# FFN eviction of a packed 4-bit gate/up projection: the four group sums split between ScalarE and VectorE into two tiles

### What does this kernel compute?

```python
def dequant_gptq(qweight, scales, zeros, groupsize):
    q = qweight[k // PACK, :] >> (k % PACK * 4)[:, None] & 15
    z = zeros[:, n // PACK] >> (n % PACK * 4)[None, :] & 15
    s = scales.astype(jnp.float32)
    zp = (z.astype(jnp.float32) + 1.0) * s
    g = k // groupsize
    return q.astype(jnp.float32) * s[g] - zp[g]
...
gate = x2 @ Wg                      # x2 [2048, 512], Wg and Wu [512, 1376]
up = x2 @ Wu
inter = gate * jax.nn.sigmoid(gate) * up
out = (inter @ Wd).astype(jnp.float16)
...
x = _layernorm(x + _L0_ffn_ref(x, ...), axis=-1)
```

### What does the change do?

Banks 0 and 1 are now both evicted by ScalarE, bank 0 into the gate (or up) tile and bank 1 into a new tile `half`. VectorE adds bank 2 to the first and bank 3 to the second, and a new plain addition (`whole_sum`) sums the two tiles. VectorE's order is interleaved so that no operation reads what the one right before it wrote: the unpacking is cut into `nibbles` and `less_zeros` with other work in between and without its `settle` wait, and the product of gate and up of slab s is made in slab s + 1. TensorE's down projections are all two slabs behind and stand at the same places in every slab, also at a quarter's beginning. The copies of the finished output banks (`y_half`) and the layer norms move to slabs 1 and 2, and 2 to 5, of the next quarter.

```diff
+    half = [sb(ffn, f"half{i}", [P, QUARTER]) for i in range(2)]
...
             for k in range(KT):
                 if m == 0 and kind == 0:
                     pe.wait_ge(sem("x1T"), 4 * q + 4)
-                elif k == 0:
-                    pe.wait_ge(sem("y_act"), v)
+                elif k < 2:
+                    pe.wait_ge(sem("y_act"), 2 * v - 1 + k)
                 else:
-                    pe.wait_ge(sem("y_dve"), 3 * (v - 1) + k)
+                    pe.wait_ge(sem("y_dve"), 2 * v - 3 + k)
...
         for q in range(4):
             for m in range(FM):
                 s = q * FM + m
-                late = s - 1 if m == 0 else s - 2
                 if q and m == 0:
                     for t in range(4 * q, 4 * q + 4):
                         x1_transpose(t)
+                products(s, 0)
+                if s >= 2:
                     down(s - 2, 0)
+                products(s, 1)
+                if s >= 2:
                     down(s - 2, 1)
-                products(s, 0)
-                if late >= 0 and not (q and m == 1) and not (q == 0 and m < 2):
-                    down(late, 0)
-                products(s, 1)
-                if late >= 0 and not (q and m == 1) and not (q == 0 and m < 2):
-                    down(late, 1)
...
         def scaled(s, kind):
-            act.wait_ge(sem("y"), 4 * (2 * s + kind) + 1)
-            if kind == 0 and s >= 2:
-                act.wait_ge(sem("inter"), s - 1)
-            act.activation((gate, up)[kind][s % 2][:], PS[:, YB, :], ACT.Copy,
-                           scale=gs[:, kind, s % FM, 0:1]).then_inc(sem("y_act"), 1)
+            v = 2 * s + kind
+            for k, to in enumerate(((gate, up)[kind][s % 2], half[kind])):
+                act.wait_ge(sem("y"), 4 * v + k + 1)
+                if k == 0 and kind == 0 and s >= 2:
+                    act.wait_ge(sem("inter"), s - 1)
+                if k == 1 and s >= 1:
+                    act.wait_ge(sem("whole_sum"), v - 1)
+                act.activation(to[:], PS[:, YB + k, :], ACT.Copy,
+                               scale=gs[:, kind, s % FM, k:k + 1]).then_inc(sem("y_act"), 1)
 
         def silu(s):
-            act.wait_ge(sem("y_dve"), 6 * s + 3)
+            act.wait_ge(sem("whole_sum"), 2 * s + 1)
             act.activation(gate[s % 2][:], gate[s % 2][:], ACT.Silu).then_inc(sem("silu"), 1)
 
...
             for m in range(FM):
                 s = q * FM + m
                 if q and m == 0:
-                    inter_hi(s - 1)
                     for t in range(4 * q, 4 * q + 4):
                         x1_transposed(t)
                 scaled(s, 0)
                 if q == 0 and m + 1 < FM:
                     whole(m + 1, 0)
-                if m:
+                if q and m == 2:
+                    y_half(4 * q - 2)
+                    y_half(4 * q - 1)
+                if s:
                     inter_hi(s - 1)
                 if q == 0:
                     weight_hi(m)
-                if q and m == 1:
-                    for t in range(4 * q - 4, 4 * q):
-                        y_half(t)
                 scaled(s, 1)
                 if q == 0 and m + 1 < FM:
                     whole(m + 1, 1)
                 silu(s)
+                if q and m == 1:
+                    y_half(4 * q - 4)
+                    y_half(4 * q - 3)
...
-        def dequant(n):
-            (kind, m), i = divmod(order[n], FM), n % RING
+        def nibbles(n):
+            i = n % RING
             dve.wait_ge(sem(f"unit{i}"), 32 * (n // RING + 1))
             if n >= 1:
                 dve.wait_ge(sem("diff"), n)
-            settle(dve.tensor_scalar(nib[:], qpack[i], nib_par[:, 0:1], nib_par[:, 1:2], ALU.bitwise_and,
-                                     ALU.logical_shift_right))
+            dve.tensor_scalar(nib[:], qpack[i], nib_par[:, 0:1], nib_par[:, 1:2], ALU.bitwise_and,
+                              ALU.logical_shift_right).then_inc(sem("nib"), 1)
+
+        def less_zeros(n):
+            (kind, m), i = divmod(order[n], FM), n % RING
+            dve.wait_ge(sem("nib"), n + 1)
             if m:
...
             dve.tensor_tensor(d16[kind][:], nib[:], zrep[i], ALU.subtract).then_inc(sem("diff"), 1)
 
-        def scaled(s, kind):
+        def scaled(s, kind, k):
             v = 2 * s + kind
+            acc = ((gate, up)[kind][s % 2], half[kind])[k - 2][:]
+            dve.wait_ge(sem("y"), 4 * v + k + 1)
+            dve.wait_ge(sem("y_act"), 2 * v + k - 1)
+            dve.scalar_tensor_tensor(acc, PS[:, YB + k, :], gs[:, kind, s % FM, k:k + 1], acc, ALU.mult,
+                                     ALU.add).then_inc(sem("y_dve"), 1)
+
+        def whole_sum(s, kind):
             acc = (gate, up)[kind][s % 2][:]
-            for k in range(1, KT):
-                dve.wait_ge(sem("y"), 4 * v + k + 1)
-                if k == 1:
-                    dve.wait_ge(sem("y_act"), v + 1)
-                else:
-                    dve.wait_ge(sem("y_dve"), 3 * v + k - 1)
-                dve.scalar_tensor_tensor(acc, PS[:, YB + k, :], gs[:, kind, s % FM, k:k + 1], acc, ALU.mult,
-                                         ALU.add).then_inc(sem("y_dve"), 1)
+            dve.wait_ge(sem("y_dve"), 4 * s + 2 * kind + 2)
+            dve.tensor_tensor(acc, acc, half[kind][:], ALU.add).then_inc(sem("whole_sum"), 1)
 
         def inter_product(s):
             dve.wait_ge(sem("silu"), s + 1)
-            dve.wait_ge(sem("y_dve"), 6 * s + 6)
+            dve.wait_ge(sem("whole_sum"), 2 * s + 2)
             dve.tensor_tensor(inter[:], gate[s % 2][:], up[s % 2][:], ALU.mult).then_inc(sem("inter"), 1)
 
...
         for q in range(4):
             for m in range(FM):
                 s = q * FM + m
+                unpack = q == 0 and m + 1 < FM
                 if q and m == 0:
-                    inter_lo(s - 1)
                     for t in range(4 * q, 4 * q + 4):
                         x1_transposed(t)
-                if q == 0 and m + 1 < FM:
-                    dequant(3 * m + 3)
-                scaled(s, 0)
-                if q == 0 and m + 1 < FM:
-                    dequant(3 * m + 4)
-                if m:
+                if unpack:
+                    nibbles(3 * m + 3)
+                scaled(s, 0, 2)
+                if unpack:
+                    less_zeros(3 * m + 3)
+                scaled(s, 0, 3)
+                if s:
+                    inter_product(s - 1)
+                if unpack:
+                    nibbles(3 * m + 4)
+                whole_sum(s, 0)
+                if unpack:
+                    less_zeros(3 * m + 4)
+                scaled(s, 1, 2)
+                if unpack:
+                    nibbles(3 * m + 5)
+                scaled(s, 1, 3)
+                if s:
                     inter_lo(s - 1)
-                scaled(s, 1)
-                if q == 0 and m + 1 < FM:
-                    dequant(3 * m + 5)
-                inter_product(s)
-                if q and 1 <= m <= 4:
-                    norm(4 * q - 5 + m)
+                if unpack:
+                    less_zeros(3 * m + 5)
+                whole_sum(s, 1)
+                if q and 2 <= m <= 5:
+                    norm(4 * q - 6 + m)
...
+        inter_product(4 * FM - 1)
         inter_lo(4 * FM - 1)
...
-                if q and 1 <= m <= 4:
-                    gpsimd_layer_norm(1, 4 * q - 5 + m, "ffn")
...
```

More of the change, by code:

```diff
@@ L473, in x1_transpose @@
         def x1_transpose(t):
-            if t >= 4 and t % 4 == 0:
-                pe.wait_ge(sem("y_act"), 2 * FM * (t // 4))
+            if t >= 4 and t % 4 < 2:
+                pe.wait_ge(sem("y_act"), 2 * (2 * FM * (t // 4) - 1) + t % 4 + 1)
             elif t >= 4:
-                pe.wait_ge(sem("y_dve"), 3 * (2 * FM * (t // 4) - 1) + t % 4)
+                pe.wait_ge(sem("y_dve"), 2 * (2 * FM * (t // 4) - 1) + t % 4 - 1)
             for k in range(KT):
@@ L524, in lora_product @@
         def lora_product(k):
+            if k < 2:
+                pe.wait_ge(sem("y_act"), 4 * ADAPT + 3 + k)
+            else:
+                pe.wait_ge(sem("y_dve"), 4 * ADAPT + 1 + k)
             if k == 0:
-                pe.wait_ge(sem("y_act"), 2 * ADAPT + 2)
                 pe.wait_ge(sem("lora"), 64)
-            else:
-                pe.wait_ge(sem("y_dve"), 3 * (2 * ADAPT + 1) + k)
             pe.matmul(PS[:, YB + k, :], la[:, k * P:(k + 1) * P], lb[:], start=True, stop=True).then_inc(sem("BA"), 1)
@@ L534, in norm_total @@
             pe.wait_ge(sem("ones"), 1)
-            pe.wait_ge(sem("y_act"), 2 * (ADAPT + 6) + 2)
+            pe.wait_ge(sem("y_act"), 4 * (ADAPT + 6) + 3)
             for j in range(KT):
@@ L543, in norm_spread @@
             pe.wait_ge(sem("cdiag"), KT)
-            pe.wait_ge(sem("y_act"), 2 * (ADAPT + 8) + 2)
+            pe.wait_ge(sem("y_act"), 4 * (ADAPT + 8) + 3)
             for j in range(KT):
@@ L1324, in dequant @@
```

(31 more changed lines are left out.)

### What does the profiler show before the change?

One profiled execution on the slowest core, in us unless ns is written; L12 is line 12 of the kernel. 1 busy time (PEld: TensorE's weight loads), 2 busy tenths in 40 slices (PEclk: granted clock), 3 DMA queues, 4 the chain that ended last, 5 costly groups with the idle time before them and its releaser, 6 DMA issues.

```text
span 1990.1 us, 28419 instructions
## 1 busy us (share of the span) xinstructions
PE 1834.5 (92%) x9920; PEld 1335.3 (67%) x9920; DVE 1359.8 (68%) x3813; ACT 887.0 (45%) x2360; POOL 482.7 (24%) x435
## 2 busy tenths in 40 slices
PE   8989878999999999999997889999968999999986
PEld 7878756777777777777775456767755555555442
DVE  2888877666666666666688998688955566666642
ACT  2323235665656665665564443234313444344441
POOL 0000003333333333333343322020220122212222
PEclk9999989999999999999998999899978999999988
DMA  5000020101010101010001330000013221122200
GB/s 190 12 22 12 11 100 29 43 1 43 1 43 1 43 1 43 1 62 1 1 1 30 94 113 1 1 0 1 0 42 88 54 55 34 43 56 55 60 12 16
DMA packets 47570, 70.65 MB, mean 35 GB/s; under 512 B 7682, under 2 KB 28195, under 8 KB 47429
## 3 DMA queue, kind: packets, MB, share of 16 engines
q1 hardware_dynamic: 47428, 68.84, 12.0%
HBM read 45.19 MB, written 4.23 MB: 25 GB/s over the span
## 4 chain that ended last, share of the span: by engine, by line
PE 63%; DVE 15%; issue 3%; ACT 1%; POOL 1%; DMA 1%; SPq 0%; DVEq 0%; POOLq 0%; ACTq 0%
PE PS L422 5%; PE PS L410 4%; PE PS L691 3%; PE PS L398 3%; PE PS L712 3%; PE PS L616 3%; PE PS L721 3%; PE PS L435 3%; PE PS L436 3%; PE PS L437 3%; DVE up L1335 3%; PE PS L680 3%; PE PS L382 3%; DVE gate L1335 3%; PE PS L659 2%
## 5 line engine op out<-in xcount | busy, mean ns | idle before, releaser
L1557 POOL TENSOR_TENSOR prob<-prob,rsum 128x512 f32<-128x512 f32 (+1 forms) x128 | 190.3, 1487 | 422.7 <-DVE rsum L1247 422.7
L868 ACT ACTIVATE prob<-prob,nmax 128x128 f32<-128x128 f32 (+1 forms) x512 | 225.1, 444 | 0.0
L1449 DVE TENSOR_REDUCE gmax<-PS 128x2 f32<-128x512 f32 x256 | 164.4, 684 | 74.8 <-PE PS L659 74.8
L1531 POOL TENSOR_TENSOR rstd<-stat,minus_half 128x1 f32<-128x1 f32 x64 | 36.1, 563 | 656.2 <-DVE stat L1124 656.2
L1028 ACT ACTIVATE gp<-PS 128x512 f32<-128x512 f32 x256 | 138.8, 596 | 122.5 <-PE PS L680 122.3
L500 PE MATMUL PS<-x1h,ints 128*128 128x512 f32 x352 | 156.0, 443 | 35.8 <-DVE gate L1335 16.1
L1241 DVE CUSTOM_DVE_ANT_0 prob<-PS,mask 128x128 f32<-128x128 f32 (+1 forms) x512 | 151.8, 353 | 5.8 <-PE PS L398 1.8
L1251 DVE TENSOR_TENSOR oTl<-PS,oTh 128x256 fp32r<-128x256 f32 x128 | 54.3, 425 | 141.4 <-ACT oTh L879 141.4
L875 ACT ACTIVATE pT<-PS 128x512 f32<-128x512 f32 (+1 forms) x128 | 103.9, 812 | 91.4 <-PE PS L410 91.4
L501 PE MATMUL PS<-x1l,ints 128*128 128x512 f32 x352 | 143.9, 409 | 0.0
L854 ACT ACTIVATE qtok<-PS 128x256 f32<-128x256 f32 x128 | 49.2, 384 | 202.8 <-DVE r L1219 202.8
(11 more groups left out here) (191 smaller groups left out, 4451.8 us busy)
## 6 DMA issues: line engine op xcount, KB each, us to landing
wt_o<-in_o_w SPq DMA_DIRECT2D x8, 1024.0 KB, 7.6
qs<-qhi SPq DMA_DIRECT2D x64, 128.0 KB, 2.4
packed<-in_qpack SPq DMA_DIRECT2D x33, 128.0 KB, 2.0
packed<-zeros SPq DMA_DIRECT2D x33, 128.0 KB, 3.0
XT<-in_xT SPq DMA_DIRECT2D x8, 512.0 KB, 3.6
wq_i<-in_wq_i SPq DMA_DIRECT2D x4, 1024.0 KB, 11.0
wt_qn<-in_qnT SPq DMA_DIRECT2D x8, 512.0 KB, 3.6
X<-in_x SPq DMA_DIRECT2D x4, 1024.0 KB, 9.0
```

The source lines that it names most:

```text
L868: ins = act.activation(p, p, ACT.Exp, bias=nmax[i % 3][:, h:h + 1], scale=-1.0, accum_out=psum_[i % 3][:, h:h + 1])
L1449: dve.tensor_reduce(gmax[t % 2][:, :, p2, g], PS[:, GS + a_, :].rearrange("p (h n) -> p h n", h=2), AX.X, ALU.max, negate=True).then_inc(s ...
L1557: pool.tensor_tensor(p, p, rsum[i % 3][:].unsqueeze(2).broadcast_to([P, HC, nk]), ALU.mult).then_inc(sem("prob"), 1)
```

### How fast was the old version?

| what | value |
|---|---|
| median of three runs | 1994.39 us |
| profiled execution, its own time | 1991.4 us |
| its span | 1990.1 us |
| TensorE (PE) busy | 1834.5 us, 92% |
| VectorE (DVE) busy | 1359.8 us, 68% |
| ScalarE (ACT) busy | 887.0 us |
| GpSimd (POOL) busy | 482.7 us |
| mean granted TensorE clock | 0.966 of full |
| granted clock, 1080 to 1175 and 1175 to 1270 us | 0.91, 0.93 |
| granted clock, 1270 to 1365 and 1365 to 1460 us | 0.96, 1.00 |
| ScalarE busy, 1270 to 1365 us | 33.57 of 95 us |
| starts of two FFN matmuls of 512 columns, third quarter | about 0.23 us apart |

### What happened to the run time?

Change in run time: -0.78%.

The changed kernel takes 1979.07 us, the median of four runs (1971.37 to 1982.3), against 1995.13 us for the kernel before in the same comparison: a ratio of 0.9922, 95% interval 0.99 to 0.9943. That is faster by 16 us, where 23 us were forecast. The profiled execution took 1971.37 us, the fastest of the four, with a span of 1970.1 us at a mean granted clock of 0.970.

What follows compares the result with a forecast made beforehand. VectorE was taken to bound the first quarter and norm slabs, TensorE's pace the others; gains of 11 to 12, 12 and 6 us summed to 29 to 30, less 6, giving 1971 us, between 1961 and 1983.

Steps and rivals of the forecast that it cites:

- the 1.06: FFN slab on VectorE: instruction work was to fall from 6.14 to 5.08 us, saving 1.06 us.
- the 0.1 forecast: First quarter: the unsettled unpacking was to save about 0.1 us more in each of ten slabs.
- the forecast 1.16: First-quarter slab: 1.06 us saved on VectorE instructions plus about 0.1 from the unsettled unpacking.
- twelve norm slabs: FFN slabs carrying a layer norm: from 7.95 to 6.9 us each, still above TensorE's 6.4, gaining 12 us.
- ScalarE's two more evictions, 0.69 us each, fit into its idle time: ScalarE in the FFN: two added evictions of 0.69 us each cost nothing, as it is busy 33.57 of 95 us.
- the way to the other side: FFN: ScalarE evicts the second bank late, TensorE's clock drops; 0.2 us lost in 44 slabs, 2003 us; slower 0.04.
- The 6.8: The other 21 FFN slabs: about 6.8 us each before, falling to TensorE's pace nearer 6.5, gaining 6 us.
- the 18 us forecast for the later quarters' slabs: Later FFN quarters: 12 us from twelve norm slabs and 6 from the other 21 slabs.
- About even: Quarter boundaries: TensorE loses two down projections as filling, but the last product no longer precedes new transposes; about no net change.
- 6 us off for them and the norm adaptation: FFN: 6 us deducted from the gain for slabs falling behind at boundaries and the steps of the norm adaptation.
- 11 to 12 us from ten slabs: First quarter: ten slabs each save 1.06 us and about 0.1 more from the unpacking, 11 to 12 us.

### Why the forecast held in direction and was too large in size

**The main cause of the measured gain.** The changed kernel took 0.9922 of the time before (0.99 to 0.9943), 16 us less. In the traces the FFN, from its first gate eviction to its last, is 19.5 us shorter. Where the time stands (us; a boundary is the distance from a quarter's last gate eviction through the next quarter's first four, three boundaries in all):

| kernel | first quarter, ten slabs | three boundaries | rest of the later quarters |
|---|---|---|---|
| before | 92.1 | 107.4 | 160.9 |
| changed | 82.8 | 98.7 | 159.4 |
| new order alone, old three multiply-adds | 79.3 | 102.0 | 167.2 |
| new sum alone, old order | 91.1 | 103.1 | 152.3 |
| changed, up evicted ahead of the high part | 84.3 | 99.7 | 148.7 |

So the two halves of the change earn in different places. The new order makes the first quarter shorter, the new sum the later slabs; and in the later slabs the new order takes back most of what the sum earns (8.6 us alone, 1.5 with both), by a wait for ScalarE: with that wait moved away they are 12.2 us shorter than before. Alone, the new sum brought the kernel to 0.9938 (0.9923 to 0.9953) and the new order to 0.9952 (0.9928 to 0.9975).

A first-quarter slab is VectorE's own work, plus what GpSimd's operations hold it up, plus idle time, read from the starts of its operations (us):

| kernel | own work | held up beside GpSimd | idle | slab |
|---|---|---|---|---|
| before | 8.29 | 1.37 | 0 | 9.66 |
| new sum alone | 7.65 | 1.84 | 0 | 9.49 |
| new order alone | 7.13 | 0.41 | 0.62 | 8.16 |
| changed | 7.01 | 0.87 | 0.69 | 8.57 |

The own work of the kernel before is borne out by a run: with GpSimd's two operations held back so that neither ran beside a nibble operation, the slab took 8.30 us.

**The price of an operation.** The forecast took 0.67 us for a multiply-add that reads nothing of its predecessor, 0.85 where it does, and 0.60 for an addition, in all 1.06 us less work in every slab. The prices were right. In a norm slab the work without the wait fell by 0.95 us, and with the up eviction moved ahead on ScalarE that slab took 6.99 us against 7.95 before; 6.9 had been forecast. In the first quarter the 1.06 doesn't hold as it stands: there an unpacking stood already between the up multiply-adds and the product that reads them (a nibble operation begins 2.37 us after the first of the three), so about 0.2 us of it could not be saved. The unpacking gave about 0.3 us in place of the 0.1 forecast: a nibble operation costs 0.32 us by the starts and not 0.43. The total of 1.28 us comes near the forecast 1.16 only because the two errors offset each other.

**Norm slabs: the step that failed.** The forecast let twelve norm slabs fall to 6.9 us and gain 12 us, since "ScalarE's two more evictions, 0.69 us each, fit into its idle time". They do fit; ScalarE idles 4.34 us just before. But ScalarE serves its queue in order, and in the changed order the up eviction stands behind the high part of the last product, which VectorE makes only after the gate multiply-adds. VectorE waits 0.82 us a norm slab for it, 28.2 us in 39 of 44 slabs of the FFN. The norm slab ended at 7.82 us and gained 0.13. The forecast named this wait, but only as the way to the other side, and left it out of the sum. That the wait is real is shown by moving the up eviction ahead of the high part: the ratio went from 0.9922 to 0.9871 (0.9855 to 0.9888), with norm slabs at 6.99 us. With the new sum alone in the old order, where the high part is early, norm slabs took 7.31 us, less than with the whole change.

**Slabs without a norm.** The forecast estimated 6.8 us for them and 6 us of gain. They stood at 6.45 us before and after, which is TensorE's pace. The 6.8 came of dividing what was left of the later quarters among them, and what was left held the boundaries. So of the 18 us forecast for the later quarters' slabs, those that lie clear of the boundaries gave 1.5.

**Boundaries.** "About even" was too low. The three boundaries took 39.50, 35.27 and 32.58 us before and 36.12, 31.22 and 31.37 after: 8.6 us less in all. One of the four norm slabs of each quarter moved out of this stretch, but the slab that it moved into takes 6.48 to 7.04 us, so little of its cost came back there. What of the moved down projections, the earlier transposes or the cheaper operations earned the gain was not isolated. With the new sum alone the second and third boundary already fell to 31.4 us each, so the moved down projections are not needed for these two. TensorE's clock is a rival for a part that no run settles: it was granted at 0.91, 0.93 and 1.00 in these stretches before and at 0.95, 0.96 and 0.95 after. At the third, 1.2 us were gained at the lower clock.

**Where it was luck.** The measured time came within 8 us of the forecast although 18 us had been counted for slabs that gave 1.5, because the boundaries, counted as nothing and with 6 us taken off for them and the norm adaptation, gave 8.6. The time bears out neither term.

**The first quarter: nearly the right sum, incomplete reason.** Forecast were 11 to 12 us from ten slabs, and these ten shrank by 9.3: eight by 9.1 together, the first two hardly. But the forecast knew neither the 0.50 us a slab won on collisions with GpSimd nor the 0.69 us lost to ScalarE; they nearly cancelled. They are tied together: once the up eviction was ahead, the wait vanished and a second collision came, and the slab took 8.75 us in place of 8.57. Holding GpSimd back until a nibble operation had passed then moved the collisions to other operations, 8.33 us.

**The collisions.** In the kernel before, a nibble operation that takes 0.40 us alone takes 1.26 when it begins during GpSimd's 1.55 us multiplication, and ends 0.15 us behind it. With GpSimd's two operations started elsewhere, and nothing else changed, the kernel before took 0.9935 (0.992 to 0.9949) of its time and its nibble operations took 0.41 us on average. GpSimd is held too: its multiplication takes 1.55 us where it begins just after a VectorE product of two SBUF tiles has begun (0.16 us behind it at 1152.75), and 1.17 us where it begins during multiply-adds from PSUM. The Trainium skill, in SBUF — State Buffer, "Who interferes with whom", states that VectorE and GpSimd share one pair of ports, held for the whole instruction by whichever began first, and that VectorE needs it in its fast two-port modes and when it reads two SBUF tiles while GpSimd reads SBUF. The traces agree for the zeros (1.01 against 0.41 us) and for the low part (1.39 against 0.68), which read two SBUF tiles, and the nibble operation is held in the same way; whether it ran in a two-port mode no row shows. They agree only in part for GpSimd's scaling of the norm, which also reads SBUF: begun at 1311.77 us and 2.08 us long, it left VectorE's sum of two SBUF tiles at 1313.01 at 0.68 us. The product of two SBUF tiles at 1312.28 took 0.80 us in place of 0.68, and still ended 0.77 us ahead of GpSimd.

**What stays open.** The slab times come from one trace of each kernel. The FFN of the changed kernel is 19.5 us shorter in them and the medians differ by 16 us; its trace is that of the fastest of its four executions. The stage ahead of the FFN, which no kernel changed, ended at 1087.2 us in the trace before and between 1089.4 and 1094.7 in those of the others, so the trace before is an early one; from the last gate eviction to the end it is 542.6 us before and 538.6 in the changed kernel, the shortest of all traces (the others up to 546.3). What makes this differ was not looked into. The changed kernel without any collision was never reached, so its 7.01 us of own work stays a sum of rows.

### What carries over to other kernels?

Count a chain on VectorE by the distance between starts, and put something else between a write and its reader: in this kernel that was worth 0.1 to 0.2 us each time for 512 elements a partition. When work moves to an idle engine, check not only its idle time but its queue: what stands ahead of the moved operation, and what that waits for. And where VectorE and GpSimd both work on SBUF, look at which operations overlap before pricing a new order: an order can win or lose 0.5 to 0.9 us a pass only by where GpSimd's operations fall.

### What did the runs show of the hardware that was not expected?

- The collisions with GpSimd come and go with the order. In the first quarter they cost 1.37 us a slab before, 0.87 in the changed kernel, 1.75 with up evicted first, and none in the kernel before with GpSimd held back.
- VectorE's multiply-adds that read a PSUM bank were not held: in the kernel before with GpSimd held back, GpSimd's multiplication began at 1141.92 us, during three gate multiply-adds begun at 1141.76, and these took 2.45 us together, as they did before without it.
- TensorE's clock fell in the first slab behind the last quarter boundary of the changed kernel, about 1.3 us after the end of a pause of 1.9 us in which TensorE waited for the low part of x1. In the windows (busy time of PE, PEld, DVE, ACT and POOL with instructions, then the granted clock, DMA share and GB/s) it is at its full level, then near its lower one, then full again, and the slab took 8.03 us where the same slab a quarter earlier took 6.48:

```profile
1355.00:1361.00 6.00, 4.10 (x27) 3.45 (x26) 4.81 (x8) 3.00 (x7) 0.00 (x0) 1.00 0.00 0
1361.00:1365.00 4.00, 4.00 (x12) 3.12 (x12) 2.70 (x4) 1.68 (x3) 0.00 (x0) 0.57 0.02 4
1365.00:1370.00 5.00, 5.00 (x23) 4.05 (x22) 2.86 (x5) 2.98 (x5) 0.00 (x0) 1.00 0.00 2
```

  Matmuls of 512 columns start 0.43 us apart at the lower level and 0.23 at the full one. The pause alone doesn't bring the fall: at the boundary a quarter earlier the same pause of 1.90 us was followed by a slab at the full clock, and so it was at the last boundary of the changed kernel with up evicted first and GpSimd held back (6.46 us, granted clock 1.00). What else it takes was not found.
